# Four layers on eight cores: the weight fetches of layer 1's mixture counted by pair of tiles, and layer 2's middle plan on at most 128 gathered tokens

**Trace summary.** The page is one execution under the profiler, slowest core; times in us unless marked ns, Lnnn a source line. Parts: engine busy times, 40 slices in busy tenths (PEclk is TensorE's granted clock), DMA queues, the critical chain, the costliest instruction groups (busy, mean ns, idle before and its releaser), DMA issues. The chain is left out here.

```text
span 1792.7 us, 30306 instructions; the slowest of 8 cores (63.8 to 1792.7 us)
## 1 busy us (share of the span) xinstructions
PE 1337.7 (75%) x10641; PEld 775.1 (43%) x10641; DVE 1052.0 (59%) x2512; ACT 837.4 (47%) x2066; POOL 638.0 (36%) x784
## 2 busy tenths in 40 slices
PE   1678988878975588677788757648788629898996
PEld 0344555545543144332444325414334325566564
DVE  1867786666736575456367534535556425676674
ACT  0345555544651355445455453315446424356363
POOL 0535345352434523533135333353223101540510
PEclk9889999989995798898899987869999758999999
DMA  5331312226102422523135133423331200150230
GB/s 149 89 66 51 79 29 75 55 75 148 30 2 74 121 73 59 150 55 70 47 98 160 49 95 86 120 68 93 104 94 35 102 6 6 51 129 12 51 90 16
DMA packets 100052, 132.79 MB, mean 74 GB/s; under 512 B 17296, under 2 KB 70416, under 8 KB 98576
## 3 DMA queue, kind: packets, MB, share of 16 engines
q1 hardware_dynamic: 87536, 93.06, 20.5%
q0 software_dynamic: 10304, 34.96, 6.6%
q10 hardware_dynamic: 2016, 2.36, 0.5%
HBM read 87.31 MB, written 29.49 MB: 65 GB/s over the span
## 5 line engine op out<-in xcount | busy, mean ns | idle before, releaser
L1313 ACT ACTIVATE prob<-ps_st 128x384 f32<-128x384 f32 (+3 forms) x1184 | 464.3, 446 | 580.0 <-PE ps_st L1226 481.9
L1346 DVE TENSOR_REDUCE mhalf<-mx 128x1 f32<-128x384 f32 (+3 forms) x868 | 493.6, 618 | 279.9 <-PE mx L1287 193.3
L1284 PE MATMUL mx<-ks,qs 125*128 125x384 bf16 (+3 forms) x1088 | 331.6, 338 | 92.8 <-DMA ks<-k_scr 27.9
L1406 POOL TENSOR_SCALAR_AFFINE_SELECT prob<-prob 128x512 f32<-128x512 f32 (+2 forms) x332 | 203.5, 625 | 542.8 <-ACT prob L1313 540.2
L1226 PE MATMUL ps_st<-qs,ks 128*128 128x384 bf16 (+3 forms) x1184 | 312.3, 320 | 79.0 <-ACT prob L1313 48.3
L1212 PE MATMUL ps_o<-prob,vst 128*32 128x128 f32 (+3 forms) x2784 | 239.0, 431 | 7.0 <-POOL prob L1406 4.9
L1284 PEld LDWEIGHTS mx<-ks,qs 125*128 125x128 bf16 x1088 | 110.2, 102 | 248.8 <-issue 97.7
L1226 PEld LDWEIGHTS ps_st<-qs,ks 128*128 128x128 bf16 x1184 | 108.4, 101 | 187.0 <-ACT prob L1313 101.6
L1287 PE MATMUL mx<-band_qk_bf,ident_bf 128*128 128x134 bf16 (+2 forms) x832 | 115.1, 219 | 0.0
L1287 PE MATMUL mx<-later_qk_bf,ident_bf 128*128 128x128 bf16 x448 | 96.6, 240 | 0.0
L1287 PEld LDWEIGHTS mx<-band_qk_bf,ident_bf 128*128 128x128 bf16 x832 | 83.3, 101 | 30.4 <-issue 2.8
(11 more groups left out here) (428 smaller groups left out, 2180.7 us busy)
## 6 DMA issues: line engine op xcount, KB each, us to landing
qs<-q_scr SPq DMA_DIRECT2D x186, 96.0 KB
ks<-k_scr SPq DMA_DIRECT2D x90, 192.0 KB
y_sorted<-stream SPq DMA_DIRECT2D x18, 256.0 KB
lkt<-o SPq DMA_DIRECT2D x64, 64.0 KB, 2.0
k_scr<-stream SPq DMA_DIRECT2D x15, 256.0 KB, 3.1
k_scr<-part SPq DMA_DIRECT2D x15, 256.0 KB, 7.2
stream<-x_sorted SPq DMA_DIRECT2D x7, 512.0 KB
stream<-stream SPq DMA_DIRECT2D x3, 1025.0 KB, 6.9
```

Source lines behind the costliest of these rows:

```text
L1284: last = nc.tensor.matmul(bank[:, j * w:(j + 1) * w], qs[g % net.stacks][row:row + R, hf, lane, (t - 4 * hf) * P:(t - 4 * hf + 1) * P], ks ...
L1313: nc.scalar.activation(prob[:, b % PROBS, h, 0:q1 - q0], ps_st[:, u % 3, 0:q1 - q0], ACT.Exp, scale=scale).then_inc(S["exped"], 1)
L1346: nc.vector.tensor_reduce(mhalf[:, e % 2, h0:h0 + heads, t - 4 * hf, part], bank[:, 0:heads * (k1 - k0)].rearrange("p (n w) -> p n w", n=h ...
L1406: nc.gpsimd.affine_select(some, some, [[0, GH], [step, z - a]], ALU.is_ge, 0.0, base=base + step * a, channel_multiplier=-step).then_inc(S ...
```

**Starting point.**

- time, median of 3 runs: 1812.91 us (1777.05 to 1819.55)
- the profiled execution: 1794.34 us, span 1792.7 us (core 4)
- PE busy on core 4: 1337.7 us (75%)
- DVE, ACT, POOL busy on core 4: 1052.0, 837.4, 638.0 us
- granted clock, cores 0, 2, 4, 6: 0.913, 0.917, 0.890, 0.912
- indirect fetches of expert weights, core 4: 84, 963 ns each on POOL
- DMA traffic of core 4: 132.79 MB, mean 74 GB/s

**Task.**

```
xn = layernorm(x)
s  = L2_attn(xn)            # layernorm, q/k/v with rope, 16 heads of 8, full attention, Wo,
                            # then x + relu(norm(x) @ W1 + b1) @ W2 + b2  (d_ff 512)
# L2_ffn: tokens = xn of all 4 rows, 4096 tokens in order
probs = softmax(tokens @ gate_w + gate_b); expert_idx = argmax(probs)
pos   = (count of earlier tokens of the same expert);  keep = pos < 80
h     = gelu(dispatch @ w1 + b1); expert_out = h @ w2 + b2
out   = keep * gate_prob * expert_out[expert_idx]
x     = x + s * silu(out)   # a token that is not kept has out = 0, so x stays
```

**Change tried.** In layer 1's mixture the one semaphore of the weight fetches becomes four, one for each pair of a window's tiles, and TensorE waits ahead of each pair's product for that pair. In layer 2 plan 1 gets another condition and another body: `count_prior` works out from the row's own tokens how many will be kept; plan 0 is none, plan 1 is 1 to 128, plan 2 is more. Plan 1 no longer runs `third_layer` and `third_tail` on half a row but `few_layer`: `few_norms` builds a selection matrix, `few_rows` gathers the kept tokens by products with it, computes k and v for all 1024 tokens, the rest of layer 2 for 128 gathered tokens (all 8 experts on each, weighted by the gate or zero), and scatters the result back by products. Two tables are added to the constants.

```diff
+    by_pool = ["ff_sent", *(f"ff_w{q}" for q in range(4)), "ff_g0", "ff_g1"]
-    by_pool = ["ff_sent", "ff_w", "ff_g0", "ff_g1"]
...
+    def pair_landed(self, k, q):
+        return 16 * sum(len([i for i in range(len(tiles)) if i // 2 == q]) for tiles in self.windows[:k + 1])
...
-                nc.gpsimd.indirect_dma_start(self.w[:, i, :], None, net.experts, ...).then_inc(S["ff_w"], 16)
+                nc.gpsimd.indirect_dma_start(self.w[:, i, :], None, net.experts, ...).then_inc(S[f"ff_w{i // 2}"], 16)
...
             for i in range(self.hid_items(k)):
                 yield self.hidden_at(k, i)
-                if i == 0:
-                    pe.wait_ge(S["ff_w"], self.of("ff_w", 16 * (tiles[-1] + 1)))
+                pe.wait_ge(S[f"ff_w{i}"], self.of(f"ff_w{i}", self.pair_landed(k, i)))
...
 def count_prior(...):
-    banks = 2 * n + (part is not None)
+    banks = 2 * n + (part is not None) + 2 * (own is not None)
...
+                if own is not None:
+                    nc.vector.tensor_copy(net.own_gate[:, :], red[:, NT * n:N])
+                    nc.vector.tensor_copy(net.own_mask[:, :, :], mask[:, NT * n:N, :])
...
+                if own is not None:
+                    step(nc.vector.tensor_scalar(room[:, :], net.count[:, :], -1.0, CAP, ALU.mult, ALU.add))
+                    step(nc.vector.scalar_tensor_tensor(out=reached[:, :], in0=room[:, :], scalar=0.0, in1=per_row[:, n, :], op0=ALU.max, op1=ALU.min))
+                    step(nc.vector.tensor_reduce(least[:, 0:1], reached[:, :], AX.X, ALU.add))
+                    step(nc.vector.tensor_scalar(short[:, 0:1], least[:, 0:1], 0.0, None, ALU.is_gt))
+                    step(nc.vector.tensor_scalar(short[:, 1:2], least[:, 0:1], float(P), None, ALU.is_gt))
+                    step(nc.vector.tensor_tensor(plan[:, :], short[:, 0:1], short[:, 1:2], ALU.add))
...
                     if n < B:
-                        count_prior(net, before, (net.x_tok, None), known=True)
+                        count_prior(net, before, own=net.x_tok)
...
             with nc.If(plan == n):
                 if n == 0:
                     double_norm(net, net.x_tok, net.xn_tok, net.in_ch, W("l3_lnw"), W("l3_lnb"), ...)
+                elif n == 1:
+                    few_layer(net, root)
+                    double_norm(net, net.x_tok, net.xn_tok, net.in_ch, W("l3_lnw"), W("l3_lnb"), ...)
                 else:
                     third_layer(net, root, n)
                     third_tail(...)
...
+def few_norms(net, pick, weight, turns, switch):
...
+                for t in range(NT):
+                    nc.gpsimd.tensor_scalar(pick[:, t, :], net.K("iota640")[:, 1:P + 1], slot[:, t:t + 1], None, ALU.is_equal)
...
+def few_rows(net, root, pick, weight, rope, switch):
...
+                def gather(dst, of):
+                    for t in range(NT):
+                        last = nc.tensor.matmul(dst, *of(t), start=(t == 0), stop=(t == NT - 1))
...
+                    last = nc.tensor.matmul(sc[:, t // 4, t % 4 * C:(t % 4 + 1) * C], back[:, t, :], s[:, :], start=True, stop=True)
...
+                    nc.vector.tensor_tensor(net.x_tok[:, four(i), :], net.x_tok[:, four(i), :], tiles(sc[:, i, :]), ALU.add)
```

More of the change, by code:

```diff
@@ L170, in constants @@
               ("slot_id", (np.arange(P)[:, None] + 80 * np.arange(8)[None, :]) * 1.0)]
+    ang = (np.arange(P)[:, None] + P * np.arange(NT)[None, :])[:, :, None] * 10000.0 ** (-2.0 * (np.arange(DH) // 2) / DH)
+    turns = np.stack([np.cos(ang), np.where(np.arange(DH) % 2 == 0, -1.0, 1.0) * np.sin(ang)], 2)
+    masks += [("rope_tok", turns.reshape(P, -1))]
+    parts += [("lane", (q % 32 // DH == np.arange(GH)) * 1.0)]
     parts.append(("ones32", (np.arange(P)[:, None] // 32 == np.arange(P)[None, :] // 32) * 1.0))
@@ L196, in __init__ @@
         self.stale_next, self.sems_before = [], None
-        self.early = {n: ctx.enter_context(nc.semaphore(n)) for n in ("x_blank", *MoeFfn.by_pool, *(n + "_again" for n in MoeFfn.by_pool), "w_switch", "w_last", "v_low", "v_high", "y_stored", "later_rows")}
+        self.early = {n: ctx.enter_context(nc.semaphore(n)) for n in ("x_blank", *MoeFfn.by_pool, "w_switch", "w_last", "v_low", "v_high", "y_stored", "later_rows")}
     def sbuf(self, name, shape, dt=F32):
@@ L221, in end_of_row @@
         self.stale_next, self.sems_before = [], None
-    n, turn = 0, ""
+    n = 0
     def tmp(self, name, shape, dt=F32):
@@ L1810 @@
                                   "ff_acc"]
-    by_pool = ["ff_sent", "ff_w", "ff_g0", "ff_g1"]
+    PAIRS = 4
+    by_pool = ["ff_sent", *(f"ff_w{q}" for q in range(4)), "ff_g0", "ff_g1"]
     apart = 0.4
@@ L1828, in __init__ @@
         self.counts = {"ff_logits": 2, "ff_soft": 8, "ff_exp": 1, "ff_top": NT, "ff_idx": NT, "ff_step": self.fetched, "ff_rank": 1,
-                       "ff_sent": self.all_sent, "ff_x": 16 * len(self.windows), "ff_w": 16 * self.tiles, "ff_xt": quads, "ff_xc": quads,
+                       "ff_sent": self.all_sent, "ff_x": 16 * len(self.windows), **{f"ff_w{q}": self.pair_landed(len(self.windows) - 1, q) for q in range(self.PAIRS)}, "ff_xt": quads, "ff_xc": quads,
                        "ff_hid": sum(map(self.hid_items, range(len(self.windows)))), "ff_gelu": 2 * self.tiles, "ff_outp": quads, "ff_y": quads,
@@ L1898, in start @@
     def start(self, S):
-        self.S = {**S, **{n: self.net.early[n + self.net.turn] for n in self.by_pool}}
+        self.S = {**S, **{n: self.net.early[n] for n in self.by_pool}}
     def done(self, n):
@@ L1993, in gpsimd @@
                     pool.wait_ge(S["ff_y"], self.of("ff_y", 2 * k))
-                nc.gpsimd.indirect_dma_start(self.w[:, i, :], None, net.experts, bass.IndirectOffsetOnAxis(ap=self.fetch[:, j:j + 1], axis=0)).then_inc(S["ff_w"], 16)
+                nc.gpsimd.indirect_dma_start(self.w[:, i, :], None, net.experts, bass.IndirectOffsetOnAxis(ap=self.fetch[:, j:j + 1], axis=0)).then_inc(S[f"ff_w{i // 2}"], 16)
         for n in range(2 * self.nt):
@@ L3643, in _, with count_prior @@
                     pool.wait_ge(S["biased"], 2)
-def count_prior(net, full, part=None, known=False):
+def count_prior(net, full, part=None, own=None):
     nc, W = net.nc, net.W
     E, n, CAP = Router.E, len(full), float(SwitchFfn.CAP)
-    banks = 2 * n + (part is not None)
+    banks = 2 * n + (part is not None) + 2 * (own is not None)
     N = 4 * banks
     xs = [x[:, t, :] for x, _ in full for t in range(NT)] + ([part[0][:, t, :] for t in range(4)] if part is not None else [])
+    xs += [own[:, t, :] for t in range(NT)] if own is not None else []
     weight = [net.prior[:, j:j + 1] for _, j in full]
-    with net.phase("count", ["stat", "var", "spread", "std", "rstd", "norm", "turned", "ch", "logits", "step", "exp", "counted"]) as (S, blk):
+    with net.phase("count", ["stat", "var", "spread", "std", "rstd", "norm", "turned", "ch", "logits", "step", "exp", "counted", "kept"]) as (S, blk):
         st = net.tmp("st", [P, N, 6])
@@ L3663, in count_prior @@
         lg, sel, mask = (net.tmp(name, [P, N, E]) for name in ("lg", "sel", "mask"))
-        red, inv = (net.tmp(name, [P, N]) for name in ("red", "inv"))
+        red, inv, first = (net.tmp(name, [P, N]) for name in ("red", "inv", "first"))
         per_row = net.tmp("per_row", [P, n + 1, E])
@@ L3667, in count_prior @@
         least, short = net.tmp("least", [P, 2]), net.tmp("short", [P, 2])
+        room = net.tmp("room", [P, E])
         plan = net.tmp("plan", [P, 1])
@@ L3674, in count_prior @@
         tiles = lambda bank: bank[:, 0:N * E].rearrange("p (t e) -> p t e", e=E)
-        groups = [(NT * j, NT * (j + 1)) for j in range(n)] + ([(NT * n, N)] if part is not None else [])
+        groups = [(NT * j, NT * (j + 1)) for j in range(n)] + ([(NT * n, N)] if N > NT * n else [])
         with blk as block:
@@ L3751, in _ @@
                 steps[0] += 1
-                nc.vector.tensor_reduce(red[:, :], sel[:, :, :], AX.X, ALU.min).then_inc(S["rstd"], 1)
+                nc.vector.tensor_reduce(first[:, :], sel[:, :, :], AX.X, ALU.min).then_inc(S["rstd"], 1)
                 dve.wait_ge(S["rstd"], len(groups) + 1)
-                nc.vector.tensor_tensor(mask[:, :, :], sel[:, :, :], per_tile(red[:, :]), ALU.is_equal).then_inc(S["step"], 1)
+                nc.vector.tensor_tensor(mask[:, :, :], sel[:, :, :], per_tile(first[:, :]), ALU.is_equal).then_inc(S["step"], 1)
+                if own is not None:
+                    nc.vector.tensor_copy(net.own_gate[:, :], red[:, NT * n:N]).then_inc(S["kept"], 1)
+                    dve.wait_ge(S["step"], steps[0])
+                    nc.vector.tensor_copy(net.own_mask[:, :, :], mask[:, NT * n:N, :]).then_inc(S["kept"], 1)
                 dve.wait_ge(S["counted"], 1)
@@ L3760, in _ @@
                                                         op0=ALU.mult, op1=ALU.add))
-                if part is None:
-                    step(nc.vector.tensor_copy(reached[:, :], net.count[:, :]))
```

(139 more changed lines are left out.)

301 lines of the change are left out of this document (added).

**Predicted.** The prediction took core 4, the slowest core, to bound the kernel. Less 14 us for the pair counts, the profiled 1794 us gives 1780 and the median 1812.9 gives 1799; it took 1788 us, range 1757 to 1812.

**Outcome.** The kernel now needs 3.4% less time.

The changed kernel takes 1760.87 us (median of 4 runs, 1731.22 to 1826.44) against 1806.56 us before. The ratio is 0.9662, with a 95% interval of 0.9587 to 0.9736: 3.4% faster. Core 0 was the slowest core in all four runs. The profiled execution took 1737.59 us, span 1735.9 us, beside 1794.34 and 1792.7 us before.

The account below looks back on a forecast made before the run.

Parts of the forecast that it names:

- Core 4 sets the end, so the gathered layer brings nothing: Whole kernel: core 4 at 1792.7 us, without layer 2, is slowest; shortening core 0 from 1734.5 us gains nothing.
- The pair counts are worth 8 to 20 us, likeliest 14: Layer 1 on core 4: waiting for weights per pair shortens the kernel's end by 8 to 20 us, likeliest 14.
- half to all: Layer 1, core 4: of 15 to 20 us of weight stops removed, this share reaches the kernel's end.
- The weights of a pair land ahead of the window's: Layer 1's weight fetches: the first pair lands several us ahead of the fourth; 15 to 20 of 23 us waits go.
- Layer 2 takes 100 to 150 us in place of 234: Layer 2 on core 0: supposed time with the gathered plan, in place of about 234 us.
- 1600 to 1650: Core 0's supposed end in us, if its gathered layer 2 took 100 to 150 us in place of 234.
- The strongest way to slower: core 0 falls into the full plan, 1842 us: Layer 2, core 0: over 128 kept tokens mean the 342 us plan, ending near 1842; over 2% slower had chance 0.05.
- The waits on x_sorted may take some back: Layer 1 on core 4: TensorE's 19.3 us of waits on x_sorted stay and may undo some of the gain.

**Why the time fell by 3.4% and not by 1.4%.**

The kernel became 3.4% faster because both parts of the change reached the end: the pair counts shortened every core with a row, and the gathered layer shortened core 0, which was the slowest core in all four runs of the comparison. Measured one after the other, with the third and fourth rows exchanged between cores 0 and 4, the counts gave 19 us and the gathered layer 51. The second part is the one that the forecast of 1788 us had given no worth.

**"Core 4 sets the end, so the gathered layer brings nothing."** This step failed. It took the order of the cores from one profile, in which core 4 was 58 us above core 0. That gap was not work alone but also place. In the profile before, core 4 had 68 us of late scores in layer 1 (ScalarE starts an exponential up to 8.1 us after the record of the score product ends) and core 0 none. In the profile after, core 4 had none and core 0 73 us (core 0's by pairing the records that are there by order and width), and core 0 read its plan 65 us later than before. So core 0 set the time, at 1735.9 us; without the gathered layer and its longer count it would have needed about 1229.0 - 4.7 + 570.1 = 1794 us. Exchanging the two rows in the kernel before put a number on the place: the fourth row took 1780.1 us on core 4 and 1736.4 on core 0, the third 1739.9 on core 0 and 1787.2 on core 4. Two more kernels with that exchange measured the gathered layer where the third row's core sets the time: with the pair counts alone 1769.4 us, with the gathered layer added 1718.5 us, 51 us less.

**With the late scores on core 4's die.** In later runs of the changed kernel they lay there by the one profile, core 4 set the time in all four, and it took 1762.8 us against 1796.4 for the kernel before on the same chip (medians of two and three runs): 1.9%, in the forecast's range. The gathered layer alone gave no gain on that chip (1823.3 us, ratio 1.0228 with an interval of 1.0065 to 1.039). So the forecast's reasoning held for the picture that it had read, and what it left out is that the picture could turn. What turned it isn't shown; the forecast had no way to know of it from one trace.

**"The pair counts are worth 8 to 20 us, likeliest 14."** The mechanism was right and the size low, at the top of its range or above. Alone they gave a ratio of 0.9887 (0.9813 to 0.9961), 20 us by the comparison, and the median of core 4 fell by 28; on the other die the fourth row's core fell from 1736.4 to 1707.3 us, 29 us. The sum took "half to all" of the removed stops. But more went than the stops: with the window's wait put back into the changed kernel, PE was busy in layer 1 for 629 us in place of 614 over the same work, at 0.84 in place of 0.88 of the clock, and 29 us of its idle time lay behind other engines. The kernel before and the one with the counts alone show it too: 633 and 616 us, at 0.86 and 0.88. That a late stop holds up all that follows in TensorE's queue, and the engines that wait for it, is the likeliest reason for those 29 us; no run shows it by itself. The *Trainium skill*, page *TensorE: Matmul & The Clock Gate*, section "HAM oscillation — how this bites in real kernels", describes a kernel in which waits for DMA between short groups of products send the engine back to its lower clock. The profiles here agree in direction.

**"The weights of a pair land ahead of the window's."** Right: TensorE's waits for weights on core 4 fell from 23.2 to 7.9 us. The change gives each pair a semaphore of its own for this. The *Trainium skill*, page *DMA: Bandwidth & Descriptors*, section "Why a DMA increments its semaphore by 16 and not by 1", says that with two transfers in flight on one semaphore a partial count doesn't tell which has landed; no run here tried one semaphore with finer counts.

**"Layer 2 takes 100 to 150 us in place of 234."** It took 171 us on core 0, so this size was too low, though the sum didn't use it; with the late scores on the other die core 0 ended at 1679.5 us (median of two runs), above the 1600 to 1650 of the forecast. The stage on core 0 (stretch, its length, busy us of PE, PEld, DVE, ACT, POOL, then PEclk, DMA share, GB/s), and the largest group of TensorE in it (line engine op, xcount, busy us and mean ns, idle before):

```profile
1229.00:1400.00 171.00, 157.95 (x761) 131.86 (x762) 45.95 (x86) 52.77 (x115) 11.45 (x16) 0.60 0.08 29
```
```profile
L4243 PEld LDWEIGHTS po<-v_tok,pT 128*128 128x128 f32 x256 | 55.3, 323 | 2.1 <-ACT pT L4340 2.1
L4243 PE MATMUL po<-v_tok,pT 128*128 128x8 f32 x256 | 54.4, 346 | 0.2 <-ACT pT L4340 0.2
```

TensorE was busy for 158 of the 171 us, at a granted clock of 0.60. The group is 256 weight loads of 128 x 128 for products of 8 columns each: fewer tokens, but an order of operands in which the loads are busy as long as the products (55.3 and 54.4 us).

**"The strongest way to slower: core 0 falls into the full plan, 1842 us."** It didn't. Core 0 took the gathered plan, and so did core 6, whose full plan of 342 us became one of 174 (1311.2 - 800.9 - 336.3).

**"The waits on x_sorted may take some back."** They fell from 19.3 to 13.4 us. What grew on core 4 in the first profile after was the wait for the negated maxima, `qs<-neg`, from 17.3 to 43.6 us. In the profile of the same kernel with the late scores on core 4 it was 16.7 us, so the change by itself doesn't make it grow.

What stays open: how the first 3.4% divides between the parts was not measured in those runs themselves. The exchanged kernels reproduce the ratio (0.9636 beside 0.9662) with 19 us from the counts and 51 from the gathered layer, and that division is carried over by argument. It is also open what sends the late scores to one die or the other. Whether the gathered plan alone makes core 4, which doesn't run it, slower is open too: its ratio of 1.0228 rests on three of the 13 runs of the kernel before, and the median of all 13, 1810.6 us, is 13 us below it and not 27.

**What to carry to other kernels.**

Where the time is the maximum over cores with unequal work, a gap between two cores of 58 us in one profile isn't safe: here a disturbance worth 44 to 47 us could leave the one core and come to the other, which turns their order. Price a change on each core that lies within the two shifts together, 91 us here, and compare spans core by core over several runs. Count a fetch by the piece that its consumer takes first, and allow for a stop that costs more than its own length where the consumer works through its queue in order: 15 us fewer of stops went with 20 to 29 us of time here. When few tokens are gathered, look at which operand becomes the one that is loaded.

**What was not expected of the hardware.**

- On one die of the chip, scores reach ScalarE late in layer 1. In the eight profiles of this study the core of that die whose records are complete has 26 to 68 us of it; the one on the other die has none in seven, and 12 us in the eighth. On core 4 before, an indirect transfer's record on GpSimd ends within 4.5 us ahead of the exponential at all 21 places, or is still running; of all score exponentials there while indirect transfers are issued, 346 of 617 lie so. Layer 0, without indirect transfers, has no late score. It was the die of cores 4 and 6 in the profile before and on the two chips of the experiments, and the die of cores 0 and 2 in the change's first profile. Ends of products are modelled in the profile, so whether the product or its signal is late can't be told, and no run took the indirect transfers away.
- The place is worth 44 us to the fourth row and 47 to the third, by exchanging the two between dies. The neighbours on the die change with the exchange, but they don't explain it: the changed kernel had its late scores on one die in its first profile and on the other in its second, with every row in the same place.
- TensorE can be busy for 92% of 171 us (158 us) and have a mean granted clock of 0.60, between the levels of 1.2 and 2.4 GHz and near the lower, in a stretch that is mostly f32 loads and products of 8 to 128 columns.
- The GpSimd record of an indirect fetch says nothing of its landing: 0.96 us each, while TensorE waited up to 8.7 us for the data. The *Trainium skill*, page *Perfetto Trace Analysis*, section "DMA Instruction — SWDGE (GPSIMD)", says that the record ends when the descriptors are written; the trace agrees.
